# Dummy products between the first score tiles, and ScalarE's ReLU in place of VectorE's minimum

## The diff under test

The negative part of q is formed by ScalarE (ReLU of -q, then the exponential of its negative) instead of by VectorE's minimum. In the last body of phase 1 VectorE takes the moments of the last chunk ahead of the residues of the one before it. TensorE takes the score tiles 8 to 11 ahead of the last transpose instead of behind it, waits for the last residual so that the bank `y_b` is free, and runs products of the identity with itself into it: two behind each maximum tile from the third on, four ahead of one memory product and two ahead of the last projection. They use `stay_warm`, which the kernel had already for its start:

```diff
 # ScalarE
                 act.activation(q_p[:, h, 0, :].bitcast(f32r), q_b[:, :], ACT.Copy).then_inc(q1_done, 1)
+                act.activation(q_neg[:, :], q_b[:, :], ACT.Relu, scale=-1.0).then_inc(q_min, 1)
...
-                act.activation(q_exp[:, :], q_neg[:, :], ACT.Exp).then_inc(q_expd, 1)
+                act.activation(q_exp[:, :], q_neg[:, :], ACT.Exp, scale=-1.0).then_inc(q_expd, 1)
 # VectorE
             def proj_residues(pair, h):
-                dve.wait_ge(q1_done, at(2, pair, h + 1))
-                dve.tensor_scalar(q_neg[:, :], q_b[:, :], 0.0, None, ALU.min).then_inc(q_min, 1)
+                dve.wait_ge(q_min, at(2, pair, h + 1))
...
-                do(proj_residues, pair, h, -1)
-                do(proj_moments, pair, h, 0)
+                if isinstance(pair, int) and 2 * pair + h == CHUNKS - 1:
+                    proj_moments(pair, h)
+                    proj_residues(pair, h - 1)
+                else:
+                    do(proj_residues, pair, h, -1)
+                    do(proj_moments, pair, h, 0)
 # TensorE
-            def first_scores(start, end):
+            def first_scores(start, end, warm=0):
                 for n in range(start, end):
                     max_scores(0, 0, 0, n // (4 * TILES), n // 4 % TILES, n % 4)
+                    if n % 2 == 1:
+                        stay_warm(warm, y_b)
...
             chunk_loop(pe, phase1)
+            pe.wait_ge(f1.res, CHUNKS)
             before, last = (CHUNKS // 2 - 1, 0), (CHUNKS // 2 - 1, 1)
             first_scores(4, 8)
+            stay_warm(4, y_b)
             memory_product(*before)
+            first_scores(8, 12, 2)
             proj_transpose(*last)
-            first_scores(8, 12)
+            stay_warm(2, y_b)
             proj(*last)
-            first_scores(12, 20)
+            first_scores(12, 20, 2)
             memory_product(*last)
-            first_scores(20, 4 * (TILES + 1))
+            first_scores(20, 4 * (TILES + 1), 2)
             pe.wait_ge(am_done, CHUNKS)
             pe.wait_ge(v_sb, CHUNKS)
-            first_scores(4 * (TILES + 1), 4 * (TILES + START))
+            first_scores(4 * (TILES + 1), 4 * (TILES + START), 2)
```

## The program it belongs to

```python
x = x + 0.5 * ffn(layernorm(x))
x = x + attn(layernorm(x))
x = x + 0.5 * ffn(layernorm(x))

# attn: 16 query heads of width 8, 8 key and value heads
q, k, v = x @ Wq, x @ Wk, x @ Wv
probs = softmax(q4 @ k4.T / sqrt(8))        # rows of 1024 keys
a_dot = probs @ v4
sigma_q = elu(q)                            # over 2 groups of 64
a_mem = (sigma_q @ memory) / (sigma_q @ memory_norm)
out = a_dot * (1 - w) + a_mem * w           # w = sigmoid(memory_weight)

# ffn: silu(x @ wg.T) * (x @ wu.T) @ wd.T, integer weights times 1/127
```

## Where the time went without the edit

| | before |
|---|---|
| median of 3 runs | 868.66 us |
| profiled execution | 868.52 us |
| its span | 866.7 us |
| TensorE busy | 844.9 us (97%) |
| VectorE busy | 764.1 us (88%) |
| ScalarE busy | 646.4 us (75%) |
| row maxima (line 756), 512 of them | 611.6 us, mean 1216 ns |
| score products for the maxima (line 936), 1024 of them | 386.0 us, mean 462 ns |

### One profiled run, no edit

One profiled execution on the slowest core, in us unless ns is written; L12 is line 12 of the kernel. 1 busy time (PEld: TensorE's weight loads), 2 busy tenths in 40 slices (PEclk: granted clock), 3 DMA queues, 4 the chain that ended last, 5 costly groups with the idle time before them and its releaser, 6 DMA issues.

```text
span 866.7 us, 18068 instructions
## 1 busy us (share of the span) xinstructions
PE 844.9 (97%) x7020; PEld 373.9 (43%) x7020; DVE 764.1 (88%) x967; ACT 646.4 (75%) x1251; POOL 246.4 (28%) x561
## 2 busy tenths in 40 slices
PE   7999978999999999999999999999999999999997
PEld 4666644333333333333333333333333333334655
DVE  2788789999999999999999999999999999932675
ACT  3566521788888888888888888888888888987442
POOL 6334221022222333222222222233322233323320
PEclk8999975899999999999999999999999999999999
DMA  3133221011100000000001011001000000000011
GB/s 107 41 107 121 97 106 39 6 29 33 37 31 30 27 28 27 28 27 28 27 27 36 31 34 31 28 27 28 27 28 28 26 28 28 2 2 2 25 37 36
DMA packets 32824, 32.26 MB, mean 37 GB/s; under 512 B 11432, under 2 KB 26600, under 8 KB 32744
## 3 DMA queue, kind: packets, MB, share of 16 engines
q1 hardware_dynamic: 32056, 30.58, 11.4%
q10 hardware_dynamic: 688, 0.59, 0.2%
HBM read 21.73 MB, written 8.39 MB: 35 GB/s over the span
## 4 chain that ended last, share of the span: by engine, by line
PE 95%; DVE 2%; ACT 1%; DMA 0%; POOL 0%; issue 0%; DVEq 0%; ACTq 0%
PE read_b L984 33%; PE bank L971 27%; PE read_b L971 12%; PE wide L875 5%; PE bank L886 5%; PE wide L876 5%; PE wide L936 4%; DVE m_neg L756 1%; PE read_b L900 1%; PE bank L864 1%; PE bank L906 1%; PE read_b L914 1%; PE bank L893 1%; PE read_b L902 0%; DMA x_n<-x 0%; ACT xn_hat L530 0%
## 5 line engine op out<-in xcount | busy, mean ns | idle before, releaser
L756 DVE TENSOR_REDUCE m_neg<-wide 128x1 f32<-128x1024 f32 x512 | 611.6, 1216 | 13.3 <-PE wide L936 12.1
L608 ACT ACTIVATE probs<-bank 128x512 f32<-128x512 f32 x704 | 398.9, 596 | 71.3 <-PE bank L971 33.2
L936 PE MATMUL wide<-k_op,q_op 60*128 60x512 f32 x1024 | 386.0, 462 | 5.4 <-DVE m_neg L756 5.4
L984 PE MATMUL read_b<-probs,v 128*32 128x256 f32 x4096 | 321.2, 391 | 0.1
L971 PE MATMUL bank<-q_op,k_op 64*128 64x512 f32 x704 | 293.0, 451 | 0.0
L608 ACT ACTIVATE probs<-read_b 128x512 f32<-128x512 f32 x320 | 190.4, 595 | 43.2 <-PE read_b L971 29.9
L971 PEld LDWEIGHTS bank<-q_op,k_op 64*128 64x128 f32 x704 | 120.6, 185 | 148.5 <-ACT probs L608 122.0
L936 PEld LDWEIGHTS wide<-k_op,q_op 60*128 60x128 f32 x1024 | 157.5, 190 | 24.7 <-DVE m_neg L756 21.9
L984 PEld LDWEIGHTS read_b<-probs,v 128*32 128x32 f32 x4096 | 84.2, 108 | 170.6 <-ACT probs L608 131.7
L971 PE MATMUL read_b<-q_op,k_op 64*128 64x512 f32 x320 | 143.2, 448 | 0.0
L462 POOL TENSOR_TENSOR r_sum<-o_s,neg 128x16 f32<-128x16 f32 x32 | 93.3, 2915 | 23.2 <-DVE o_s L782 23.2
(11 more groups left out here) (86 smaller groups left out, 423.6 us busy)
## 6 DMA issues: line engine op xcount, KB each, us to landing
q_op<-q_spill SPq DMA_DIRECT2D x64, 128.0 KB
k_op<-k_spill SPq DMA_DIRECT2D x128, 64.0 KB
q_spill<-q_p SPq DMA_DIRECT2D x8, 512.0 KB
q_op<-m_rows SPq DMA_DIRECT2D x248, 4.0 KB
x_n<-x SPq DMA_DIRECT2D x8, 256.0 KB, 3.0
x_r<-x SPq DMA_DIRECT2D x8, 256.0 KB, 3.5
k_spill<-k_p SPq DMA_DIRECT2D x8, 256.0 KB
out<-out_c SPq DMA_DIRECT2D x8, 256.0 KB, 2.3
```

What stands on the lines that cost most here:

```text
L608: act.activation(probs[:, i % 2, g, 4 * half:4 * half + 4, :].rearrange("p t s -> p (t s)"), t_b[(4 * i + q) % 3][:, :], ACT.Exp, scale=SM ...
L756: dve.tensor_reduce(m_neg[:, par, g, st:st + 1], wide[g][:, :], AX.X, ALU.max, negate=True).then_inc(a_used, 1)
L936: i = mm(wide[g][:, 512 * half:512 * half + 512], q_op[rows, slot, P * st:P * st + P], k_op[rows, slot, 512 * half:512 * half + 512], star ...
L984: m = mm(pv_b[VPAD * b:VPAD * b + VPAD, CH // 2 * g:CH // 2 * g + CH // 2], v9[:, par, i, :], probs[:, i % 2, g, :, SQ * b:SQ * b + SQ], s ...
```

## A guess before measuring

VectorE's reductions set the pace at the first maxima, losing waits at the low clock: 1.97 + 1.79 + 2.3 us and twice 0.6 us gained, about 1 us for ReLU and 1 us for dummies lost, leaving 5.3 us: 863.4 us (860.8 to 867.4).

## On the chip

The kernel needs nearly the same time, 0.36% less.

The change takes 864.92 us (median of 13 runs, 863.35 to 867.48) where the kernel before takes 868.66: a ratio of 0.9964, 95% interval 0.9954 to 0.9973. The profiled execution took 865.5 us, its span is 863.7 us, 3.0 us less than before.

What follows compares the result with a forecast made beforehand.

Steps and rivals of the forecast that it cites:

- the last chunk's moments ahead: Last chunk's moments before the residues: normalisation starts about 2 us earlier, fourth to sixth maxima no longer stand behind it.
- The dummies hold the clock: First maxima, ahead of the attention loop: dummies fill the gaps before the clock's fall, holding 2.4 GHz; a tile's scores need 0.7 us.
- the 1.79 us wait in the loop's second step: VectorE's wait for score products at the low clock, ahead of 157.08 us; its 1.79 us were counted as gained.
- the loop only shifts: Attention loop: it was expected only to shift in time.
- The minimum taken from VectorE: VectorE no longer takes the minimum: twice 0.6 us counted as gained.
- new waiting for ScalarE's ReLU: Last chunk: about 1 us of waiting for ScalarE's ReLU, counted against the gain.
- The wait of 1.97 us ahead of the fifth tile: VectorE's wait for score products at the low clock, ahead of 120.69 us; its 1.97 us were counted as gained.
- the small ones: Ten smaller VectorE waits between the two large ones, about 2.3 us together, counted as gained.
- A dummy in front of a due product: TensorE: about 1 us lost where a dummy stands in front of a product that is due.
- the 1.17 of the forecast: Two dummies of about 0.24 us each and a tile's scores: 1.17 us on TensorE, just a reduction's time.
- The forecast's slow case: Clock falls all the same: dummies take 0.47 us each, some 17 tiles add about 14 us, 882 us.

## Review

### Why the prediction was right, and where it was off

The forecast was 5.3 us less (863.4 us); measured are 3.74 us less (864.92 against 868.66 us, ratio 0.9964, 0.9954 to 0.9973). The direction was right and the size was too large.

**The main cause.** The gain comes from a shorter path to the last chunk's projection while TensorE's clock is held at 2.4 GHz, and it takes both parts. The mark for it is when VectorE begins to turn (transpose) the first pair's maxima for the attention loop, counted from the first maximum. There the change is 2.47 us ahead of the kernel before (31.95 against 34.42 us). With the new order and no dummies the lead is 0.50 us, because the clock falls in the last projection; over the whole kernel that variant was slower than before (870.71 us, 1.0018 times its time). With the dummies and the old order it was 4.23 us behind (872.36 us, 1.0039): TensorE idles 0.79 us ahead of a memory product and 1.83 us ahead of the last transpose, the clock falls there, and the dummies run at half speed in front of the projection. With the old order and those two waits filled by eleven more dummies the clock held at 1.00, but the lead was only 0.33 us and the time that of before (867.53 us, 0.9998). So the dummies that hold the clock give 0.33 us without the order, the order without the dummies 0.50, both together 2.47.

**Where the order acts.** The forecast moved the last chunk's moments ahead so that its normalisation starts about 2 us earlier. It did, by 2.35 us counted from the first maximum (ScalarE's at 114.14 us instead of 116.69). But the transpose behind it did not start earlier: at 10.87 us from the first maximum, 10.86 before, and 10.86 in the old order with the waits filled. Its rows waited 2.41 us for TensorE. What the traces show in its place is that the fifth and sixth tiles now lie ahead of the transpose: the projection follows the start of the transpose after 1.28 us, where it takes 3.54 us in the old order with the waits filled. That is 2.25 us earlier from the first maximum, about the 2.14 us between these two kernels at the turning.

**The dummies hold the clock.** Right until they end. The granted clock is 1.00 through 147 us in the change, where it was 0.50 for most of the time from 116 us on before; but it then falls to 0.50, as the first steps of the attention loop have no dummies. The forecast counted the 1.79 us wait in the loop's second step among what goes away, and also said that the loop only shifts. The wait was 1.79 us before and after. With eight dummies in the loop's first two steps as well, the clock stayed at 1.00, this wait was 0.41 us and the kernel took 863.22 us. That this meets the forecast's 863.4 is partly luck, as other terms of the sum were off too. This is the step that failed: the dummies were taken to help a stretch that lies behind the last of them. In the profiled executions 2.86 us of the forecast's 5.3 are there when the second pair's maxima are turned, and the 1.79 us are the larger part of the rest.

**The minimum taken from VectorE, 1.2 us, against about 1 us of new waiting for ScalarE's ReLU.** The forecast left 0.2 us of it; the runs show nothing. With the minimum put back on VectorE the first pair's maxima were turned at the same time (31.94 against 31.95 us), and the kernel took 865.48 us, 0.9966 of before. VectorE waits either way: 1.69 us for the last chunk's ReLU, or 1.21 us for its projection and then the minimum; and for the chunk before 0.53 us for the exponential, or the minimum and no wait.

**The wait of 1.97 us ahead of the fifth tile, and the small ones.** Half right. The fifth tile begins without a wait, as its scores moved ahead of the transpose. But VectorE now waits behind the sixth tile, 1.21 us for the last chunk's projection even without the ReLU, where it waited 0.34 us before. Of the ten smaller waits, 2.3 us, two of 0.18 us are left, both in the loop.

**A dummy in front of a due product, 1 us.** Borne out, and at full clock. The last transpose starts 10.87 us from the first maximum with the dummies and 10.14 without them, 0.73 us sooner, with the clock at 1.00 in both. Behind the projection two scores and two dummies take 1.30 us a tile, not the 1.17 of the forecast, and a reduction 1.23: TensorE is the slower one, and VectorE starts each of the last four tiles ahead of the turning about 0.08 us late. At the low clock it is much more: with the dummies in the old order VectorE waited 3.17 us for the projection. The forecast's slow case, 882 us with the clock low throughout, did not come even there: the clock was back at 128 us, and that kernel took 872.36 us.

Not settled: how much of the order's part is the moments and how much the score tiles ahead of the transpose, as they were not tried apart; the start of the transpose points to the tiles. Whether fewer dummies hold the clock as well, at less cost, was not tried either.

### What to carry to other kernels

Products that only hold TensorE's clock pay if they close the long waits ahead of the critical products; here two waits of 0.79 and 1.83 us left open were enough for the clock to fall, and then they stood in the path at half speed. Order the work first so that the waits are short, fill the rest, and carry the filling on until the steady loop runs, as the clock fell again here where it stopped. Count what the filling costs at full clock too: here it put the last transpose off by 0.73 us. An operation moved to another engine gains nothing if the engine it left then waits for it: read the wait at that place before counting its duration.

### What the runs showed of the hardware

A busy TensorE did not bring the clock back at once. It was granted 0.50 while it was busy nearly all the time: 4.54 of 5 us before the change (135 to 140 us), and 5.00 of 5 us with the new order and no dummies (150 to 155 us). The kind of product does not tell the two levels apart either: score products on 60 or 64 of the 128 rows, and in the second stretch also value products, fill them, and the same products ran at 1.00 in the loop of the kernel before (160 to 165 us, 5.00 of 5 us busy). What came before the falls were waits of TensorE: of 1.88 and of 1.31 us before the change; of 1.23, 0.40 and 0.69 us with the new order and no dummies; of 0.79 and 1.83 us with the dummies in the old order; and two of 0.40 us at the loop's entry after the change. Not every wait did it: one of 0.98 us at 157 us before the change left the clock at 1.00. Where dummies filled these waits, it stayed at 1.00 until they ended. What decides it beyond that stays open.

When the clock comes back varies between runs of like programs. The change and its variant with the minimum on VectorE have the same TensorE program, and in both the clock fell between 147 and 148 us; it was back at the end of 153 to 154 us in the first and within 161 to 162 us in the second. Two stretches of one microsecond of the change, then one of the variant:

```profile
153.00:154.00 1.00, 1.00 (x5) 0.59 (x5) 0.00 (x0) 0.00 (x0) 0.00 (x0) 0.52 0.00 0
154.00:155.00 1.00, 0.26 (x1) 0.00 (x0) 0.99 (x1) 0.60 (x1) 0.00 (x0) 1.00 0.00 0
```

```profile
161.00:162.00 1.00, 1.00 (x12) 0.32 (x10) 0.33 (x2) 0.59 (x2) 0.00 (x0) 0.92 0.00 0
```

Between these two executions that makes 2.7 us by the second pair's turning (56.44 against 53.71 us from the first maximum), where the first pair's came at the same time, and the spread of the times goes with the clock: among the change's 13 runs the four with a mean clock of 0.996 took 863.35 to 864.19 us, the two with 0.989 took 867.35 and 867.48. With the clock held through the loop's entry the six runs lay between 862.62 and 864.28 us. The Trainium skill (TensorE: Matmul & The Clock Gate, "What's actually happening") says of the start of a kernel that how many products run slowly before the clock rises differs from run to run of the same kernel. The mean clocks of the change's 13 runs, 0.989 to 0.996, show the like for the entry of the loop.
